# Value, up and down products of a gated cross-attention block, taken two by two

## The chip, the cores and the metric

The kernel runs on one core of a Trainium2 chip. The metric is the device time of one execution, in microseconds (us). Engines: TensorE (PE: products and transposes, its weight loads are shown as PEld), VectorE (DVE), ScalarE (ACT), GpSimd (POOL), SyncE (SP, which issues nearly all DMAs).

## The reference

For 32 sequences of 128 tokens, width 256, 16 heads of depth 16, hidden width 1024:

```python
x = x + tanh(g_xattn) * attention(value=ctx, key=ctx, query=layernorm(x), mask, Wq, bq, Wk, bk, Wv, bv, Wo, bo)
x = x + tanh(g_ffn) * ffn(layernorm(x))
# attention: softmax(q k^T / 4, masked keys) v, then Wo
# ffn: h = bitlinear(x, w_fc) + gate * (x v^T fast_b^T u^T); r = max(h, 0); bitlinear(r * r, w_proj)
# bitlinear(x, w) = x @ (clip(round(w / scale), -1, 1) * scale)^T, scale = mean |w| of a row
```

## The kernel before, in words

The 32 sequences are taken in 8 groups of 4 (SG = 4, so a group has two pairs). Products run in float32r with high and low halves (x = hi + lo, each product as hi*hi, lo*hi, hi*lo), while score products, mixes of values and transposes run in plain float32. The steps of the work are named, and each engine executes its part of one common list of steps in the list's order. The function period returns that list for one group g, as four blocks; a step is written (distance, name, arguments) and works on group g + distance, so that one pass of the list holds steps of the group's own attention, of the FFN of the groups g-1 and g-2, and of the projections of group g+1. The list runs for g = 0 and 1 (shortened at the start), g = 2, a loop for 3 to 5, g = 6 and 7 (shortened at the end), and tail() follows. The order of steps in the lists is written by hand; engines meet only at semaphores. An engine that waits holds up everything that stands behind in its queue.

A block b of the list begins with S1 (max_scores, L652): the scores of all heads of sequence b, into the four banks of bank_score. DVE takes the maximum in two halves (Max, take_max, L1033, each over 128x1024). Turn4 transposes the evicted mix of an earlier sequence, DVE divides by the denominators (Norm4, L1042), Turn2 (L711) transposes the result attn, ACT and DVE split it (AttnHigh, AttnLow), then comes S2 (exp_scores of PE, L674): the scores once more, less the maximum. S2 writes bank_score again, so it waits for both halves of Max:

```python
pe.wait_ge(max_taken, 2 * (n + 2))
```

Out (L717) is the output product, into columns 256 to 511 of bank_mix; DVE adds the residual (OutSum, out_sum, L1056, the sum is x1) and takes statistics. Shift (L669) transposes the maxima of sequence b into columns 0 to 127 of the same bank, after the sum made from the Out before it:

```python
need(pe, x1_made, SG * g + b - 1)
```

ACT copies the maxima (MaxRow), SP loads them into q_stack (ShiftLoad), and Mix (L689) multiplies probabilities and values, after which ACT evicts (Evict) and the next block begins.

Between these stand steps of other groups. XTurn, XProj and XVal use one bank, bank_x. XTurn (L609) transposes normalised x of the next group, XTHigh (ACT) and XTLow (DVE) split it; XProj (L621) are the query and key products. XVal (x_val, L639) is the value product of one sequence, six products of 128x256 into the left half of bank_x, and ValSum (val_sum, L1024) adds the bias and writes vals; each XVal waits for the ValSum before it. The FFN of a group has eight tiles: Up u (L752, five products of 128x512 into bank u % 2 of bank_f), Relu and the high half of the square on ACT (L905), Square on POOL (L1152), SqLow on DVE (L1091); Up u waits for Relu u-2. Down b (L769) is the down product of sequence b, 16 products into bank b % 2 of bank_f; DVE scales it (Gain, L1098), POOL adds it to the kept x1 (Sum), SP stores. Norm2, XNorm, XStats and Stats2 are DVE's normalisations. 

## Time and profile before

| | us |
|---|---|
| three runs, median | 481.88 |
| three runs, lowest to highest | 480.42 to 482.05 |
| the profiled execution | 484.59 |
| its span, as the profile shows it | 482.8 |
| first S1 of group 2 to first S1 of group 7 (five groups) | 252.13 |

The rows further down are from the profiled execution and count from the start of its span. In a timeline row stand the start, the time from the first instruction's start to the last one's end, engine, line, operation, what is written and read, and in brackets the idle time of the engine before it with what ended it. PE's rows overlap, as its products are pipelined; the distance from one start to the next is what a step takes from its successor. The groups' first S1 start at 31.58 (g = 0), 84.76, 141.18, 191.46, 242.01, 292.52, 343.05 and 393.31 us (g = 7); the tail begins at 439.53 us.

### The profile page before, as it was taken

Reading aid. Unit: us, or ns where it says so; the run is one execution under the profiler, and the core shown is the slowest. Engines: PE = TensorE matmul, PEld = TensorE weight load, DVE = VectorE, ACT = ScalarE, POOL = GpSimd, SP = SyncE. Lnnn points to the kernel's source line nnn. Section 1 sums busy time; section 2 is a strip of 40 time slices with the busy share of each in tenths; the row PEclk is TensorE's granted clock in tenths of the full one; section 3 lists DMA queues with packets and bytes.
Section 4 is the critical chain, followed back from the end, with each engine's and each line's share of the span. In section 5 each row is a group of like instructions: output and inputs, shape, how many; then the busy total and the mean of one; then the engine's idle time right before and its main releaser. Section 6 shows DMA issues by size and latency. Waiting matters only on the chain.

```text
span 482.8 us, 13127 instructions
## 1 busy us (share of the span) xinstructions
PE 432.6 (90%) x4968; PEld 357.0 (74%) x4968; DVE 294.4 (61%) x621; ACT 251.5 (52%) x407; POOL 182.4 (38%) x204
## 2 busy tenths in 40 slices
PE   2437989689999999999999999999999999898986
PEld 2325568567778878887889777987888788677985
DVE  6424546756686468656775668546965465556543
ACT  3131462134674468436764577347735682377724
POOL 6110142403353345343535153434424262235544
PEclk9855899668999999999999999999999999999999
DMA  6951021014110421034102410151112111300001
GB/s 195 271 148 46 8 82 25 24 29 130 25 46 19 117 90 38 21 65 146 30 22 56 149 37 22 38 161 39 30 30 84 31 42 24 92 3 2 24 30 37
DMA packets 31386, 30.31 MB, mean 63 GB/s; under 512 B 6108, under 2 KB 28628, under 8 KB 31340
## 3 DMA queue, kind: packets, MB, share of 16 engines
q1 hardware_dynamic: 31084, 29.16, 21.6%
q10 hardware_dynamic: 256, 0.52, 0.5%
q8 instruction: 30, 0.49, 0.5%
q14 instruction: 16, 0.13, 0.1%
HBM read 16.80 MB, written 4.21 MB: 44 GB/s over the span
## 4 chain that ended last, share of the span: by engine, by line
PE 77%; DVE 7%; issue 5%; ACT 5%; DMA 3%; POOL 1%; ACTq 1%; DVEq 0%; POOLq 0%
PE bank_f L764 11%; PE bank_x L636 8%; PE bank_score L665 7%; PE bank_mix L701 7%; PE bank_score L685 6%; PE bank_f L791 5%; PE bank_mix L576 5%; PE bank_f L792 5%; PE bank_x L576 5%; PE bank_f L576 4%; PE bank_mix L708 3%; PE bank_f L767 3%; ACT relu L909 2%; DMA q_stack<-qk 2%; PE bank_x L617 1%
## 5 line engine op out<-in xcount | busy, mean ns | idle before, releaser
L1156 POOL TENSOR_TENSOR square<-relu 128x512 f32<-128x512 f32 (+1 forms) x72 | 75.1, 1045 | 85.0 <-ACT relu L909 82.3
L1038 DVE TENSOR_REDUCE maxima<-bank_score 128x8 f32<-128x1024 f32 x64 | 78.0, 1220 | 46.6 <-PE bank_score L665 46.6
L867 ACT ACTIVATE probs<-bank_score 128x1024 f32<-128x1024 f32 x64 | 62.0, 1020 | 16.7 <-PE bank_score L685 16.7
L909 ACT ACTIVATE relu<-bank_f,fc_scale 128x512 f32<-128x512 f32 (+1 forms) x72 | 45.5, 632 | 31.7 <-PE bank_f L767 31.7
L1095 DVE TENSOR_TENSOR sq_lo<-square,sq_hi 128x512 fp32r<-128x512 f32 (+1 forms) x72 | 46.0, 651 | 22.6 <-POOL square L1156 22.6
L1162 POOL TENSOR_TENSOR kept<-y,kept 128x256 f32<-128x256 f32 x32 | 23.7, 742 | 88.3 <-DVE y L1101 88.2
L665 PE MATMUL bank_score<-k_stack,q_stack 17*128 17x128 f32 x1024 | 39.9, 294 | 14.2 <-DMA q_stack<-qk 13.8
L791 PE MATMUL bank_f<-pj_tern,sq_hi 128*128 128x256 f32 x200 | 50.4, 291 | 0.0
L665 PEld LDWEIGHTS bank_score<-k_stack,q_stack 17*128 17x128 f32 x1024 | 33.6, 196 | 22.4 <-DMA q_stack<-qk 14.2
L792 PE MATMUL bank_f<-pj_tern,sq_lo 128*128 128x256 f32 x200 | 48.4, 281 | 0.0
L764 PE MATMUL bank_f<-nt_hi,fc_tern 128*128 128x512 f32 (+1 forms) x144 | 46.4, 403 | 0.0
L914 ACT ACTIVATE sq_hi<-relu 128x512 fp32r<-128x512 f32 (+1 forms) x72 | 42.1, 585 | 2.3
L764 PE MATMUL bank_f<-nt_lo,fc_tern 128*128 128x512 f32 (+1 forms) x144 | 41.5, 370 | 0.0
L1140 POOL TENSOR_TENSOR res<-res,bias_o 128x256 f32<-128x256 f32 x32 | 22.9, 735 | 46.7 <-DMA res<-in_x 46.7
L685 PE MATMUL bank_score<-q_stack,k_stack 18*128 18x128 f32 x1024 | 39.4, 292 | 1.2 <-DVE maxima L1038 0.8
L685 PEld LDWEIGHTS bank_score<-q_stack,k_stack 18*128 18x128 f32 x1024 | 33.3, 194 | 9.5 <-issue 6.9
L875 ACT ACTIVATE mix_t<-bank_mix 128x512 f32<-128x512 f32 x32 | 19.2, 599 | 40.1 <-PE bank_mix L701 39.9
L791 PEld LDWEIGHTS bank_f<-pj_tern,sq_hi 128*128 128x128 f32 x200 | 37.7, 189 | 1.2 <-issue 0.7
L701 PE MATMUL bank_mix<-probs,vals 128*32 128x128 f32 x1024 | 35.4, 280 | 3.4 <-ACT max_rows L861 3.4
L792 PEld LDWEIGHTS bank_f<-pj_tern,sq_lo 128*128 128x128 f32 x200 | 37.8, 189 | 0.0
L880 ACT ACTIVATE at_hi<-bank_mix 128x256 fp32r<-128x256 f32 x32 | 12.1, 377 | 46.7 <-PE bank_mix L714 46.7
L701 PEld LDWEIGHTS bank_mix<-probs,vals 128*32 128x32 f32 x1024 | 26.8, 111 | 11.7 <-issue 7.1
(152 smaller groups left out, 872.0 us busy)
## 6 DMA issues: line engine op xcount, KB each, us to landing
x_in<-in_x SPq DMA_DIRECT2D x8, 512.0 KB, 3.9
c_in<-in_ctx_t SPq DMA_DIRECT2D x8, 512.0 KB, 4.7
res<-in_x SPq DMA_DIRECT2D x16, 256.0 KB, 2.8
out_x<-kept SPq DMA_DIRECT2D x16, 256.0 KB, 2.8
q_stack<-qk SPq DMA_DIRECT2D x112, 32.0 KB, 2.0
k_stack<-qk SPq DMA_DIRECT2D x112, 32.0 KB
q_stack<-max_rows SPq DMA_DIRECT2D x128, 2.0 KB
fc_in<-in_w_fc_t SPq DMA_DIRECT2D x1, 1024.0 KB, 7.2
```

Source lines behind the costliest of these rows:

```text
L576: mm = pe.matmul(dst, lhs, rhs, start=n == 0, stop=n == len(pairs) - 1)
L665: mm = pe.matmul(bank_score[:, r, j * SEQ:(j + 1) * SEQ], q_stack[rows, j, toks], k_stack[rows, j, toks], start=True, stop=True)
L685: mm = pe.matmul(bank_score[:, r, j * SEQ:(j + 1) * SEQ], k_stack[rows, j, toks], q_stack[rows, j, toks], start=True, stop=True)
L701: mm = pe.matmul(bank_mix[STRIP * j:STRIP * (j + 1), quarter * SEQ:(quarter + 1) * SEQ], vals[:, b, h, :], probs[:, h, :], start=True, sto ...
L764: pe.matmul(dst, fc_tern[:, k, hid], t[:, k, cols], start=n == 0, stop=False)
L791: pe.matmul(dst, sq_hi[:, u, toks], pj_tern[:, u, :], start=u == 0, stop=False)
L792: mm = pe.matmul(dst, sq_lo[:, u, toks], pj_tern[:, u, :], start=False, stop=u == HC - 1)
L867: act.activation(probs[:, 8 * t:8 * (t + 1), :].rearrange("p h t -> p (h t)"), bank_score[:, 2 * t:2 * t + 2, :].rearrange("p r n -> p (r ...
L909: act.activation(relu[:, u % 2, cols], bank_f[:, u % 2, 0:cols.stop - cols.start], ACT.Relu, scale=fc_scale[:, u:u + 1]).then_inc(relu_mad ...
L1038: dve.tensor_reduce(maxima[:, b, 0:HEADS].rearrange("p (j r) -> p r j", r=QUARTERS)[:, 2 * t:2 * t + 2, :], bank_score[:, 2 * t:2 * t + 2, ...
L1095: dve.tensor_tensor(sq_lo[:, u, cols], square[:, u % 2, cols], sq_hi[:, u, cols].bitcast(F32), ALU.subtract).then_inc(sq_lo_made, 1)
L1156: pool.tensor_tensor(square[:, u % 2, cols], relu[:, u % 2, cols], relu[:, u % 2, cols], ALU.mult).then_inc(square_made, 1)
```

## The change

Value products are taken in pairs of sequences: the step XVal now has a pair as its argument, runs the twelve products of two sequences into the two halves of bank_x, and one ValSum over 128x512 adds the bias to both and raises vals_made once (all waits on vals_made and v_projected count pairs). In the list, XVal 0 (pair 0 of the next group) stands in block 3 and XVal 1 in block 1, in place of single ones in blocks 3 (two), 0 and 1. The tiles of the up product stand as neighbours, 0 and 1, 2 and 3, 4 and 5, 6 and 7; the first pair moves behind Shift 2 and XProj 3, the third behind Shift 3, and Up 6 goes from the end of block 3 into block 0 (and the tail). Down 0 and 1 stand together in block 0, Down 2 and 3 together behind Shift 1 in block 1. In block 0 Turn2 goes ahead of Turn3. In group 0 the three single value products of block 0 become one pair.

```diff
@@ -67,32 +67,32 @@
         (0, "S1", 0),
         (-1, "Turn4", 2),
         (0, "Max", 0, 0), (-1, "Norm4", 2),
-        (-2, "Up", 7), (-2, "Relu", 7), (-2, "Square", 7),
-        (-1, "Turn3", 0), (-1, "NtHigh", 0),
-        (-1, "Turn2", 2), (-1, "AttnHigh", 2), (0, "Max", 0, 1), (-1, "AttnLow", 2),
-        (0, "XVal", 2), (-2, "SqLow", 6),
-        (-1, "S2", 3), (-1, "Exp", 3, 0), (-1, "Exp", 3, 1), (0, "ValSum", 2), (-1, "NtLow", 0),
+        (-2, "Up", 6), (-2, "Relu", 6), (-2, "Square", 6), (-2, "SqLow", 5),
+        (-2, "Up", 7),
+        (-1, "Turn2", 2), (-1, "AttnHigh", 2), (-2, "Relu", 7), (-2, "Square", 7), (0, "Max", 0, 1), (-1, "AttnLow", 2),
+        (-1, "Turn3", 0), (-1, "NtHigh", 0), (-2, "SqLow", 6),
+        (-1, "S2", 3), (-1, "Exp", 3, 0), (-1, "Exp", 3, 1), (-1, "NtLow", 0),
         (-1, "Out", 2), (-1, "OutSum", 2), (-2, "SqLow", 7),
         (1, "XTurn", 0),
         (0, "Shift", 0), (0, "MaxRow", 0), (0, "ShiftLoad", 0), (1, "XTHigh", 0), (1, "XTLow", 0),
-        (-2, "Down", 0),
+        (-2, "Down", 0), (-2, "Down", 1),
         (-1, "Mix", 3, 0), (-1, "Mix", 3, 1), (-1, "Evict", 3), (-2, "Gain", 0), (-2, "Sum", 0),
         (1, "XTurn", 1), (1, "XTHigh", 1), (1, "XTLow", 1), (0, "ResBias", 0),
-        (-2, "Down", 1), (-2, "Gain", 1), (-2, "Sum", 1),
+        (-2, "Gain", 1), (-2, "Sum", 1),
         (0, "StackQ", 1), (0, "StackK", 1), (-2, "Store", 0), (2, "XLoad"),
     ]
     block1 = [
         (0, "S1", 1),
         (-1, "Turn4", 3),
         (0, "Max", 1, 0), (-1, "Norm4", 3),
-        (-2, "Down", 2), (0, "Max", 1, 1),
+        (0, "XVal", 1), (0, "Max", 1, 1),
         (-1, "Turn2", 3), (-1, "AttnHigh", 3), (-1, "AttnLow", 3),
-        (0, "XVal", 3), (1, "CtxHigh"), (0, "ValSum", 3), (-2, "Gain", 2), (-2, "Sum", 2), (1, "CtxLow"),
+        (1, "CtxHigh"), (0, "ValSum", 1), (1, "CtxLow"),
         (0, "S2", 0), (0, "Exp", 0, 0), (0, "Exp", 0, 1),
         (-1, "Out", 3), (-1, "OutSum", 3), (-1, "Stats2", 1), (-1, "Rstd2", 1),
         (1, "XProj", 0), (1, "Bias", 0),
         (0, "Shift", 1), (0, "MaxRow", 1), (0, "ShiftLoad", 1), (0, "Load", 1),
-        (-2, "Down", 3), (-1, "Norm2", 1),
+        (-2, "Down", 2), (-2, "Down", 3), (-1, "Norm2", 1), (-2, "Gain", 2), (-2, "Sum", 2),
         (0, "Mix", 0, 0), (0, "Mix", 0, 1), (0, "Evict", 0), (-2, "Gain", 3), (-2, "Sum", 3), (-2, "Store", 1),
         (1, "XProj", 1), (1, "Bias", 1), (2, "CLoad"),
     ]
@@ -107,37 +107,32 @@
         (-1, "LowRank"), (-1, "LowHigh"), (0, "AttnLow", 0), (-1, "LowLow"),
         (0, "S2", 1), (0, "Exp", 1, 0), (0, "Exp", 1, 1), (1, "StackQ", 0),
         (0, "Out", 0), (0, "OutSum", 0), (2, "XStats"),
-        (-1, "Up", 0),
-        (0, "Shift", 2), (0, "MaxRow", 2), (0, "ShiftLoad", 2), (-1, "Relu", 0), (-1, "Square", 0), (2, "XRstd"),
-        (1, "XProj", 3), (1, "Bias", 3), (1, "StackK", 0), (-1, "SqLow", 0),
+        (0, "Shift", 2), (0, "MaxRow", 2), (0, "ShiftLoad", 2),
+        (1, "XProj", 3), (1, "Bias", 3), (1, "StackK", 0),
+        (-1, "Up", 0), (-1, "Relu", 0), (-1, "Square", 0), (2, "XRstd"),
+        (-1, "Up", 1), (-1, "Relu", 1), (-1, "Square", 1), (-1, "SqLow", 0),
         (0, "Mix", 1, 0), (0, "Mix", 1, 1), (0, "Evict", 1),
-        (-1, "Up", 1), (-1, "Relu", 1), (-1, "Square", 1),
     ]
     block3 = [
         (0, "S1", 3),
         (0, "Turn4", 1),
         (0, "Max", 3, 0), (0, "Norm4", 1),
         (-1, "Up", 2), (-1, "Relu", 2), (-1, "Square", 2),
+        (-1, "Up", 3),
+        (0, "Turn2", 1), (0, "AttnHigh", 1), (-1, "Relu", 3), (-1, "Square", 3), (0, "Max", 3, 1), (0, "AttnLow", 1), (-1, "SqLow", 1),
         (1, "XVal", 0),
-        (0, "Turn2", 1), (0, "AttnHigh", 1), (0, "Max", 3, 1), (0, "AttnLow", 1), (-1, "SqLow", 1),
-        (-1, "Up", 3), (-1, "Relu", 3), (-1, "Square", 3), (-1, "SqLow", 2), (1, "ValSum", 0),
-        (0, "S2", 2), (0, "Exp", 2, 0), (0, "Exp", 2, 1),
+        (0, "S2", 2), (0, "Exp", 2, 0), (0, "Exp", 2, 1), (-1, "SqLow", 2), (1, "ValSum", 0),
         (0, "Out", 1), (0, "OutSum", 1), (0, "Stats2", 0), (0, "Rstd2", 0), (-1, "SqLow", 3),
-        (-1, "Up", 4),
-        (0, "Shift", 3), (0, "MaxRow", 3), (0, "ShiftLoad", 3), (-1, "Relu", 4), (-1, "Square", 4), (1, "Load", 0),
-        (2, "XNorm"),
-        (-1, "Up", 5),
-        (0, "Mix", 2, 0), (0, "Mix", 2, 1), (0, "Evict", 2), (-1, "Relu", 5), (-1, "Square", 5), (-1, "SqLow", 4),
-        (0, "Norm2", 0),
-        (-1, "Up", 6), (-1, "Relu", 6), (-1, "Square", 6), (-1, "SqLow", 5),
-        (1, "XVal", 1), (1, "ValSum", 1),
+        (0, "Shift", 3), (0, "MaxRow", 3), (0, "ShiftLoad", 3), (1, "Load", 0),
+        (-1, "Up", 4), (-1, "Relu", 4), (-1, "Square", 4), (2, "XNorm"),
+        (-1, "Up", 5), (-1, "Relu", 5), (-1, "Square", 5), (-1, "SqLow", 4),
+        (0, "Mix", 2, 0), (0, "Mix", 2, 1), (0, "Evict", 2), (0, "Norm2", 0),
     ]
     if before == 0:
         block0 = [
             (0, "S1", 0),
-            (0, "Max", 0, 0), (0, "XVal", 0), (0, "ValSum", 0), (0, "Max", 0, 1), (0, "XVal", 1), (0, "ValSum", 1),
+            (0, "Max", 0, 0), (0, "XVal", 0), (0, "ValSum", 0), (0, "Max", 0, 1),
             (0, "Shift", 0), (0, "MaxRow", 0), (0, "ShiftLoad", 0),
-            (0, "XVal", 2), (0, "ValSum", 2),
             (1, "XTurn", 0), (1, "XTHigh", 0), (1, "XTLow", 0), (1, "XTurn", 1), (1, "XTHigh", 1), (1, "XTLow", 1),
             (0, "ResBias", 0), (2, "XLoad"),
         ]
@@ -168,6 +163,7 @@
 
     return [(-1, "Keep", 1),
             (0, "Turn4", 2), (0, "Norm4", 2),
+            (-1, "Up", 6), (-1, "Relu", 6), (-1, "Square", 6), (-1, "SqLow", 5),
             (-1, "Up", 7), (-1, "Relu", 7), (-1, "Square", 7),
             (0, "Turn3", 0), (0, "NtHigh", 0), (-1, "SqLow", 6),
             (0, "Turn2", 2), (0, "AttnHigh", 2), (0, "AttnLow", 2), (0, "NtLow", 0),
...
@@ -636,18 +632,22 @@
                     mm = pe.matmul(x_bank(g, 2 + m), w[:, which, k, cols], t[:, k, :], start=n == 0, stop=n == 3 * DC - 1)
                 mm.then_inc(qk_projected, 1)
 
-            def x_val(g, b):
-                if b == 0:
+            def x_val(g, pair):
+                if pair == 0:
                     pe.wait_ge(qk_biased, 2 * DC * (g + 1))
                     need(pe, w_split, 2)
-                elif b == 3 and not last_group(g):
+                elif not first_group(g) and not last_group(g):
                     pe.wait_ge(xt_lo_made, 2 * (g + 1) + 2)
                 else:
-                    pe.wait_ge(vals_made, SG * g + b)
-                toks = slice(b * SEQ, (b + 1) * SEQ)
-                split_product(bank_x[:, 0:D], [(t[:, k, toks], w[:, 2, k, :])
-                                               for w, t in ((w_hi, ct_hi), (w_lo, ct_hi), (w_hi, ct_lo)) for k in range(DC)]
-                              ).then_inc(v_projected, 1)
+                    if first_group(g):
+                        pe.wait_ge(xt_lo_made, 4)
+                    pe.wait_ge(vals_made, PAIRS * g + pair)
+                for n in range(2):
+                    toks = slice((2 * pair + n) * SEQ, (2 * pair + n + 1) * SEQ)
+                    mm = split_product(bank_x[:, n * D:(n + 1) * D],
+                                       [(t[:, k, toks], w[:, 2, k, :])
+                                        for w, t in ((w_hi, ct_hi), (w_lo, ct_hi), (w_hi, ct_lo)) for k in range(DC)])
+                mm.then_inc(v_projected, 1)
 
             def max_scores(g, b):
                 if b == 0:
...
@@ -1021,14 +1021,16 @@
                 dve.tensor_tensor(xt_lo[:, :, cols], x_bank(g, half).rearrange("p (c t) -> p c t", c=DC),
                                   xt_hi[:, :, cols].bitcast(F32), ALU.subtract).then_inc(xt_lo_made, 1)
 
-            def val_sum(g, b):
-                dve.wait_ge(v_projected, SG * g + b + 1)
-                if isinstance(g, int) and g == 0:
+            def val_sum(g, pair):
+                dve.wait_ge(v_projected, PAIRS * g + pair + 1)
+                if first_group(g):
                     dve.wait_ge(consts_made, 2)
                 else:
-                    need(dve, mix_done, 2 * (SG * (g - 1) + b + 1))
-                dve.tensor_tensor(vals[:, b, :, 0:DEPTH], bank_x[:, 0:D].rearrange("p (h d) -> p h d", h=HEADS),
-                                  bias_v[:, :].rearrange("p (h d) -> p h d", h=HEADS), ALU.add).then_inc(vals_made, 1)
+                    need(dve, mix_done, 2 * (SG * (g - 1) + 2 * pair + 2))
+                dve.tensor_tensor(vals[:, 2 * pair:2 * pair + 2, :, 0:DEPTH],
+                                  bank_x[:, :].rearrange("p (s h d) -> p s h d", s=2, h=HEADS),
+                                  bias_v[:, :].rearrange("p (h d) -> p h d", h=HEADS).unsqueeze(1).to_broadcast([P, 2, HEADS, DEPTH]),
+                                  ALU.add).then_inc(vals_made, 1)
 
             def take_max(g, b, t):
                 n = SG * g + b
```

## Rows read from the trace of the kernel before

**Rows 1.** The page, part 1: busy time of PE, share of the span, instructions.

```profile
...
PE 432.6 (90%) x4968; PEld 357.0 (74%) x4968; DVE 294.4 (61%) x621; ACT 251.5 (52%) x407; POOL 182.4 (38%) x204
...
```

**Rows 2.** Windows (busy by engine): group 1, groups 2 to 6, group 7.

```profile
...
core 0: us, PE busy (x) PEld busy (x) DVE busy (x) ACT busy (x) POOL busy (x), PEclk, DMA share, GB/s
...
84.76:141.18 56.42, 48.82 (x540) 39.38 (x540) 38.22 (x82) 27.08 (x44) 19.54 (x18) 0.82 0.18 49
141.18:393.31 252.13, 249.99 (x3042) 207.53 (x3041) 165.37 (x347) 149.13 (x241) 102.64 (x114) 1.00 0.23 61
393.31:439.53 46.22, 42.41 (x565) 34.97 (x565) 27.57 (x56) 24.48 (x40) 16.41 (x20) 1.00 0.13 36
...
```

**Rows 3.** Windows: the four blocks of one steady group.

```profile
...
242.01:255.49 13.48, 13.10 (x166) 11.09 (x165) 9.43 (x17) 7.63 (x13) 5.00 (x6) 1.00 0.11 26
255.49:268.02 12.53, 12.53 (x161) 10.95 (x160) 6.68 (x16) 4.83 (x7) 5.42 (x6) 1.00 0.37 99
268.02:280.04 12.02, 12.02 (x140) 9.23 (x140) 7.79 (x19) 7.97 (x13) 3.82 (x5) 1.00 0.36 108
280.04:292.52 12.48, 12.48 (x147) 10.20 (x147) 10.24 (x21) 9.43 (x16) 6.45 (x8) 1.00 0.12 27
...
```

**Rows 4.** Waits of PE, whole span: total, times, longest.

```profile
...
PE bank_mix L714 <- DVE attn L1048: 6.8, 5, 3.3
PE bank_mix L672 <- DVE x_and_norm L1060: 4.4, 9, 0.9
...
PE bank_x L576 <- DVE vals L1030: 0.8, 2, 0.5
...
```

**Rows 5.** Timeline of PE, end of one steady group and start of the next.

```profile
...
235.58 0.50 PE L576 MATMUL bank_mix<-w_hi,at_hi 128*128 128x256 f32 x2
...
236.40 0.63 PE L764 MATMUL bank_f<-nt_hi,fc_tern 128*128 128x512 f32 x2
...
237.57 0.27 PE L672 MATMUL bank_mix<-ident,maxima 128*128 128x128 f32 x1
237.60 0.71 PE L764 MATMUL bank_f<-nt_hi,fc_tern 128*128 128x512 f32 x2
...
238.94 1.08 PE L701 MATMUL bank_mix<-probs,vals 128*32 128x128 f32 x32
...
246.50 1.17 PE L685 MATMUL bank_score<-q_stack,k_stack 18*128 18x128 f32 x32
...
249.63 0.30 PE L672 MATMUL bank_mix<-ident,maxima 128*128 128x128 f32 x1 [0.36 <-DVE x_and_norm L1060]
...
253.00 0.66 PE L617 MATMUL bank_x<-ident,x_in 128*128 128x128 f32 x4
253.41 0.36 PE L791 MATMUL bank_f<-pj_tern,sq_hi 128*128 128x256 f32 x1
...
260.01 1.17 PE L685 MATMUL bank_score<-q_stack,k_stack 18*128 18x128 f32 x32
...
```

**Rows 6.** Chain that ended last: start, us, what; a value product.

```profile
...
282.96 0.71 PE bank_x L576 x6
...
```

**Rows 7.** Timeline of DVE, one steady group.

```profile
...
254.33 0.69 DVE L1021 TENSOR_TENSOR xt_lo<-bank_x,xt_hi 128x512 fp32r<-128x512 f32 x1 [1.72 <-ACT xt_hi L838]
...
287.11 0.42 DVE L1060 TENSOR_TENSOR x_and_norm<-bank_mix,res 128x256 f32<-128x256 f32 x1 [0.49 <-PE bank_mix L576]
...
291.49 1.55 DVE L1076 TENSOR_SCALAR x_and_norm<-x_and_norm,n_mean,n_rstd 128x256 f32<-128x256 f32 x2
...
```

**Rows 8.** Timeline of PE, block 1 of group 7: Out, then Shift.

```profile
...
411.74 0.51 PE L576 MATMUL bank_mix<-w_hi,at_hi 128*128 128x256 f32 x2
...
413.33 0.30 PE L672 MATMUL bank_mix<-ident,maxima 128*128 128x128 f32 x1 [0.61 <-DVE x_and_norm L1060]
...
```

**Rows 9.** Timeline of PE, block 2 of group 0: S1, then S2.

```profile
...
59.32 1.17 PE L665 MATMUL bank_score<-k_stack,q_stack 17*128 17x128 f32 x32
...
63.69 1.17 PE L685 MATMUL bank_score<-q_stack,k_stack 18*128 18x128 f32 x32 [0.79 <-DVE maxima L1038]
...
```

More of the change, by code:

```diff
@@ L611, in x_turn @@
                 if half == 0:
-                    need(pe, vals_made, SG * (g - 1) + 3)
+                    need(pe, vals_made, PAIRS * (g - 1) + 1)
                 elif not first_group(g):
@@ L626, in x_proj @@
                     pe.wait_ge(xt_lo_made, 2 * g + 2)
-                    need(pe, vals_made, SG * g)
+                    need(pe, vals_made, PAIRS * g)
                 elif not first_group(g):
@@ L692, in mix @@
                 if t == 0:
-                    pe.wait_ge(vals_made, n + 1)
+                    pe.wait_ge(vals_made, PAIRS * g + b // 2 + 1)
                     if b == SG - 1 and last_group(g):
@@ L772, in down @@
                 if bank == "x":
-                    pe.wait_ge(vals_made, SEQS)
+                    pe.wait_ge(vals_made, PAIRS * GROUPS)
                 elif bank == "score":
@@ L842, in ctx_high @@
                 act.wait_ge(c_loaded, 16 * (g + 1))
-                need(act, v_projected, SG * g)
+                need(act, v_projected, PAIRS * g)
                 act.activation(ct_hi[:, :, :], c_in[:, :, :], ACT.Copy).then_inc(ct_hi_made, 1)
```

## The prediction

> **What bounds the kernel now.** I read the page's first part, then the busy times by stretch, then the list of waits of TensorE (PE), then its timeline. PE is busy for 432.6 us of a span of 482.8 us, more than any other engine [rows 1]. By stretch it is plainer: in the five steady groups (141.18 to 393.31 us, 50.4 us each) PE is busy for 249.99 of 252.13 us at a granted clock of 1.00, that is 2.4 GHz, while VectorE (DVE) is busy for two thirds [rows 2]. One steady group splits into four blocks of 13.48, 12.53, 12.02 and 12.48 us, each beginning with a score product S1; in the last three PE has no idle time at all, in the first 0.38 us [rows 3]. So in a steady group whatever PE does or waits for is the time, and a wait that comes new is added in full. Waits of PE total few microseconds; the ones that bear on this change are those of Shift (L672) for the sum x1 and of Turn2 (L714) for attn [rows 4].
>
> A timeline shows more than the idle column. I take from the start of a step to the start of the next, which also counts the time that PE spends switching. An output product Out (235.58) takes 0.82 us to the next step. An Up (tile of the up product) between Out and Shift takes 1.17 us (236.40 to 237.57); an Up between Shift and Mix takes 1.34 us (237.60 to 238.94) [rows 5]. The work is the same; 0.17 us is the price of a run of float32r products standing between plain float32 steps, for entering and leaving it.
>
> **What is saved.** Counting float32r runs (Up, Down, XVal, XProj, Out, LowRank without another kind between) in the step lists gives 20 in a group before and 15 after: block 0 goes from 5 to 3, each other block from 5 to 4. Five runs at 0.17 us are 0.85 us a group. Against it stand four new neighbours: Mix directly before S1 (twice), Turn3 before S2, XTurn before S1. No row of a steady group shows these. Bounds: 0, as Mix to XTurn has no visible price, and 0.10 us each, somewhat over half of the 0.17. I take 0.10, since S1 and Mix are tiled and entered at that price from an Up; saved are then 0.45 us a group, with 0.85 as the other end. The Trainium skill (TensorEngine Tiling, Key Properties) says that changing the tiling mode drains TensorE; S1 and Mix are tiled differently, so by it Mix before S1 costs the drain (the sum as I have it), and by the lower bound 0.2 us a group less.
>
> The products themselves stay: a value product of one sequence takes 0.71 us [rows 6], and four still run in a group. The paired addition ValSum takes about 0.69 us, as XTLow does on the same bank and shape [rows 7], in place of two shorter ones; DVE has the room (6.68 us busy in block 1 [rows 3]), and where it now stands nobody waits for it. The first two waits of XVal for ValSum in group 0 (0.8 us [rows 4]) disappear. The DMA queue on SP gets its orders in the same sequence, and no block gives it less time than its issues take now; Store, ShiftLoad and the stacks are costed at nothing, hidden behind the longer group.
>
> **What is added.** (a) **Shift behind Out, blocks 2 and 3.** Shift of sequence b waits for x1_made of sequence b-2 (L671), which is the sum that DVE makes from the Out just before it. Today an Up 0 or Up 4 lies between and hides that. The change moves those Ups behind Shift. Where nothing lies between today, Out starts at 411.74 and Shift at 413.33 after an idle 0.61 us on x1 [rows 8]: 1.59 us against 0.82, so 0.77 us each. Behind the waiting Shift stand XProj 3, the Ups, Mix; all of PE's queue. Two such waits: 1.54 us a group (1.2 by the idle column alone).
>
> (b) **S2 in block 1.** S2 waits for both halves of the maximum of the S1 before it (L680), and DVE makes these with Norm4 between them. Where PE has too little to do, S1 starts at 59.32 and S2 at 63.69, released by the maxima: 4.37 us [rows 9]. Today S2 of block 1 starts 260.01 - 255.49 = 4.52 us after S1, covered by Down 2 and one value product. A Down takes 2.07 us with its switches (253.41 to 255.49, the block's end) [rows 5, 3]. Without Down 2 and with one more value product, PE is ready at 4.52 - 2.07 + 0.71 = 3.2 us. Besides, Down 1 no longer stands between XTurn 1 and S1. XTLow starts 1.33 us after XTurn (253.00 to 254.33) and takes 0.69 us, and Gain 1 follows in DVE's queue [rows 5, 7]: free at 2.3 us. S1 now starts 0.5 us after XTurn, and its 1.10 us and a hand-over of 0.2 us make the scores ready at 1.8 us. So the maximum starts 0.5 us late, S2 comes at 4.9 us, and the wait, shared by Turn2 and S2, is 1.65 us (1.15 if DVE is free at once).
>
> (c) **Block 0.** S2 comes today after 246.50 - 242.01 = 4.49 us. SqLow 5, some 0.6 us, now stands between the two halves of the maximum, so 4.37 becomes 5.0. DVE may also be late for the first half: from OutSum in block 3 to the end of Norm2 it needs 5.93 us (287.11 to 291.49 + 1.55) [rows 7]; block 3 is shorter by an Up, and I get 0 to 0.45 us. I take S2 at 5.2 us. Then S2 1.10 and Out to Shift 1.59 us; from Shift to the block's end 255.49 - 249.63 = 5.86 us today [rows 5], about 5.75 with one run less and XTurn before S1. Together 13.6 us for 13.48: the longer wait for the maxima replaces today's waits for ValSum and x1.
>
> Blocks, in sum: block 0 +0.1; block 1 +0.71 (value product) - 0.1 + 1.65 = +2.25; block 2 +0.77 - 0.17 + 0.10 = +0.7; block 3 +0.77 - 1.17 (Up 6 left) - 0.17 + 0.10 = -0.5. That is +2.5 us a steady group, 12.5 us for five.
>
> **The ends.** Group 7 (46.22 us [rows 2]) has the same block 1 without XTLow: about +1.2; its tail loses the Up that hid the eviction ahead of Turn4: about +0.8 in all. I put +2 (0.5 to 3). Groups 0 and 1 run in part at a lower clock (0.82 in group 1 [rows 2]) and wait for DVE anyway (3.3 us at Turn2 [rows 4]); there a value product leaves the way of S2 in block 0 of group 1, some 0.7 us at 2.4 GHz and up to twice that at 1.2 GHz, and the waits for ValSum go: -2 (-3 to 0). The sum is 12.5 us: 484.59 us of the profiled execution become 497.1. That execution was 2.7 us over the median of 481.88, so on the median: 494.4 us.
>
> Bounds for a steady group: least -0.85 + 1.2 + 1.15 - 0.5 = +1.0, most +3.2. With the ends at theirs, +2.5 to +19 us, 484.4 to 501. All low ends at once is unlikely, and I start at 486.
>
> **The rivals.**
> - *PE's new waits are slack* (faster). If a group were paced by something outside PE's queue, the waits (a) and (b) would only take the place of others, and the saved switches and the first groups would remain: 5 x 0.85 + 2 = 6.3 us less, 475.6 us. It decides from the point where a group holds over 3.2 us of idle PE time that could be given up. Against: PE idles 2.1 us in all five steady groups, 0.43 us each [rows 2]. 5 in 100.
> - *Wait (b) is hidden* (little change). If DVE begins the maximum in block 1 early and S2 is not held, only (a) is left and part of it is paid by the switches: +0.85 us a group, 4 us in all, 486 us, and with (a) at its low end within 0.5% of before, about 484. For: today's S2 in block 1 comes 0.15 us later than rows 9 need. Against: the 3.2 us of cover against 4.37. 12 in 100, 7 of them within 0.5%.
> - *The clock falls* (slower still). The granted clock was lower in group 1, where PE waited 3.3 us at one place [rows 2, 4]. If block 1's waits did that in each steady group, a group would cost some 56.4 us like group 1 instead of 50.4: 512 us or more. Against: group 7 holds the wait of 0.61 us at a clock of 1.00 [rows 2, 8]. 3 in 100.
>
> **How the numbers follow.** My forecast (a and b both paid) has 80 in 100. All of it and the clock's case, and 5 of the second rival's 12, are slower by over 0.5%: 88. Within 0.5%, about what a measurement of this kernel can tell from no change, 7; faster 5. The range 486 to 501 us leaves out the faster and unchanged cases and the clock's.
>
> **What would show it.** In blocks 2 and 3 of the changed kernel Shift stands 1.6 us behind Out with an idle of about 0.6 us on x1; in block 1 S2 starts 4.4 to 4.9 us after S1, with Turn2 waiting for attn and S2 for the maxima; the second Up of a pair takes 1.17 us where it follows the first; steady groups last about 53 us. I am wrong if PE stays free of idle time there, if the groups stay at 50 us, or if the granted clock in 141 to 400 us leaves 1.00.

## The result, and the profile after

The changed kernel takes 502.73 us (median of 4 runs, 499.52 to 504.32), the kernel before beside it 481.19 (480.42 to 482.05): a ratio of 1.0436 [1.0397, 1.0476], slower. The forecast was 494.4 us, at most 501. The profiled execution took 504.27 us, its span is 502.5 us against 482.8.

The page's first part, the counterpart of [rows 1]:

```profile
PE 431.1 (86%) x4968; PEld 359.6 (72%) x4968; DVE 293.8 (58%) x605; ACT 249.8 (50%) x407; POOL 184.8 (37%) x204
```

The busy times by stretch, the counterpart of [rows 2]: the five steady groups, then group 7.

```profile
137.86:410.19 272.33, 254.74 (x3045) 212.73 (x3041) 165.86 (x338) 148.22 (x241) 105.00 (x114) 0.98 0.21 56
410.19:457.40 47.21, 42.03 (x568) 35.08 (x564) 28.86 (x55) 24.71 (x42) 17.60 (x21) 1.00 0.13 36
```

Here lies the whole difference: 272.33 us for 252.13. PE's idle time in it has grown from 2.14 to 17.59 us, and its busy time by 4.75 us, though its work is the same. A longer busy time for the same products means a lower clock, and the granted clock of the stretch is 0.98. From the first S1 to group 2, 106.74 us pass instead of 109.60; from group 7's first S1 to the last product 88.41 instead of 85.61: 2.9 us less and 2.8 us more. The 2.9 us are no more than scatter may give: runs 2 and 3 below have the same steps until group 2 begins, and took 105.73 us there (granted clock 0.85) and 109.30 us (0.82) in their one profiled execution each.

Blocks, as in [rows 3]: first block 1 of group 3, then the four blocks of group 4.

```profile
205.45:221.61 16.16, 15.07 (x166) 12.94 (x166) 7.48 (x17) 5.41 (x9) 5.46 (x6) 0.89 0.36 98
246.47:260.72 14.25, 13.13 (x167) 11.29 (x163) 10.17 (x16) 8.09 (x14) 5.85 (x6) 1.00 0.09 25
260.72:275.30 14.58, 13.49 (x167) 11.62 (x166) 7.48 (x17) 5.41 (x9) 5.49 (x6) 1.00 0.38 103
275.30:288.15 12.85, 12.08 (x140) 9.44 (x139) 7.17 (x19) 8.18 (x14) 2.56 (x4) 1.00 0.28 82
288.15:300.15 12.00, 11.39 (x145) 9.40 (x141) 8.99 (x20) 8.06 (x14) 7.22 (x9) 1.00 0.11 24
```

Every block now has idle time of PE. The list of its waits, as in [rows 4] (sum in us, times, longest), for the five steady groups alone:

```profile
PE bank_mix L672 <- DVE x_and_norm L1062: 8.0, 15, 0.8
PE bank_score L685 <- DVE maxima L1040: 7.5, 10, 0.8
PE bank_mix L714 <- DVE attn L1050: 2.0, 5, 0.4
```

Shift for x1, S2 for the maxima, Turn2 for attn: the three that the prediction named, 17.5 us in sum, which is all of the idle time. In the kernel before, the same list of these groups has 1.7 us of Shift alone.

But block 1 of group 3 is 1.6 us longer than that of group 4, with the same waits. PE's timeline of both (group 3, then group 4):

```profile
209.02 0.44 PE L714 MATMUL bank_mix<-ident,attn 128*128 128x128 f32 x2 [0.39 <-DVE attn L1050]
210.15 1.17 PE L685 MATMUL bank_score<-q_stack,k_stack 18*128 18x128 f32 x32 [0.69 <-DVE maxima L1040]
211.26 0.66 PE L572 MATMUL bank_mix<-w_hi,at_hi 128*128 128x256 f32 x2
...
212.57 1.05 PE L632 MATMUL bank_x<-xt_hi,w_hi 128*128 128x512 f32 x2
...
264.29 0.44 PE L714 MATMUL bank_mix<-ident,attn 128*128 128x128 f32 x2 [0.39 <-DVE attn L1050]
265.42 1.17 PE L685 MATMUL bank_score<-q_stack,k_stack 18*128 18x128 f32 x32 [0.69 <-DVE maxima L1040]
266.53 0.50 PE L572 MATMUL bank_mix<-w_hi,at_hi 128*128 128x256 f32 x2
...
267.34 0.63 PE L632 MATMUL bank_x<-xt_hi,w_hi 128*128 128x512 f32 x2
```

Up to the end of S2 both are alike; then XProj's pair of products takes 1.05 us in one group and 0.63 in the other. Cut into short stretches, group 3's block 1 shows the granted clock:

```profile
209.40:211.20 1.80, 1.11 (x33) 0.98 (x32) 1.62 (x3) 1.33 (x2) 0.30 (x1) 1.00 0.11 30
211.20:214.90 3.70, 3.70 (x19) 3.16 (x13) 1.09 (x5) 1.94 (x2) 2.76 (x3) 0.54 0.22 50
214.90:221.60 6.70, 6.70 (x73) 5.74 (x71) 1.58 (x4) 1.43 (x3) 1.68 (x3) 1.00 0.60 175
```

S2 still ran at 2.4 GHz; Out and XProj 0 behind it, to 214.9 us, nearly all at 1.2 GHz, and what follows at 2.4 GHz again. Before the clock fell PE had waited 0.39 and 0.69 us in that block. The fall happens in block 1 of groups 3, 5 and 6, not of groups 2 and 4, and nowhere else in the five groups: 16.16, 16.17 and 16.25 us against 14.67 and 14.58, so a fall costs 1.57 us, 4.7 us in all. That is PE's longer busy time.

### The profile page after: what moved, and what is told of

Read it like the earlier page. It is cut to its first block, busy times and chain, and to the rows that moved or that the text cites. A ratio compares the mean times of both kernels' runs of the same rounds, so it can differ in the third digit from the quotient of the medians.

```text
span 502.5 us, 13087 instructions
## 1 busy us (share of the span) xinstructions
PE 431.1 (86%) x4968; PEld 359.6 (72%) x4968; DVE 293.8 (58%) x605; ACT 249.8 (50%) x407; POOL 184.8 (37%) x204
## 4 chain that ended last, share of the span: by engine, by line
PE 62%; DVE 15%; issue 9%; POOL 4%; ACT 3%; DMA 3%; ACTq 1%; DVEq 0%; SPq 0%; POOLq 0%
PE bank_x L632 8%; PE bank_f L764 6%; PE bank_score L685 6%; PE bank_score L665 5%; PE bank_mix L572 5%; DVE maxima L1040 5%; PE bank_f L791 5%; PE bank_mix L701 5%; PE bank_f L792 5%; PE bank_f L572 3%; POOL square L1158 2%; PE bank_x L572 2%; DVE sq_lo L1097 2%; DMA q_stack<-qk 2%; DVE x_and_norm L1078 2%
## 5 line engine op out<-in xcount | busy, mean ns | idle before, releaser
L1158 POOL TENSOR_TENSOR square<-relu 128x512 f32<-128x512 f32 (+1 forms) x72 | 77.2, 1074 | 102.8 <-ACT relu L909 92.5
L1097 DVE TENSOR_TENSOR sq_lo<-square,sq_hi 128x512 fp32r<-128x512 f32 (+1 forms) x72 | 50.3, 711 | 39.3 <-POOL square L1158 39.2
L791 PE MATMUL bank_f<-pj_tern,sq_hi 128*128 128x256 f32 x200 | 49.1, 286 | 0.0
L685 PEld LDWEIGHTS bank_score<-q_stack,k_stack 18*128 18x128 f32 x1024 | 32.6, 190 | 19.0 <-issue 11.1
L764 PE MATMUL bank_f<-nt_hi,fc_tern 128*128 128x512 f32 (+1 forms) x144 | 44.4, 389 | 0.0
L1134 POOL TENSOR_TENSOR ct_lo<-c_in,ct_hi 128x1024 fp32r<-128x1024 f32 x8 | 19.3, 2414 | 40.1 <-ACT ct_hi L844 40.1
```

The lines of the kernel that those rows point to most:

```text
L685: mm = pe.matmul(bank_score[:, r, j * SEQ:(j + 1) * SEQ], k_stack[rows, j, toks], q_stack[rows, j, toks], start=True, stop=True)
L764: pe.matmul(dst, fc_tern[:, k, hid], t[:, k, cols], start=n == 0, stop=False)
L791: pe.matmul(dst, sq_hi[:, u, toks], pj_tern[:, u, :], start=u == 0, stop=False)
L1097: dve.tensor_tensor(sq_lo[:, u, cols], square[:, u % 2, cols], sq_hi[:, u, cols].bitcast(F32), ALU.subtract).then_inc(sq_lo_made, 1)
L1158: pool.tensor_tensor(square[:, u % 2, cols], relu[:, u % 2, cols], relu[:, u % 2, cols], ALU.mult).then_inc(square_made, 1)
```

## The experiments

Theory: three new waits cost the time, those of Shift (a), of block 1 (b) and of block 0 (c), and the falls of the clock in block 1 follow from (b). Rival: pairing itself costs. The table holds what the traces showed, the mean blocks of the five steady groups among it (from S1 to S1), and counts the falls of the clock in these groups. Blocks and falls are those of one profiled execution of each kernel; how many falls the other executions had is not on record. "Ratio" is against the kernel before on the same chip, whose median was 481.2 to 482.1 us.

| run | us, median | ratio, 95% | block 0 | 1 | 2 | 3 | falls |
|---|---|---|---|---|---|---|---|
| kernel before | 481.19 | | 13.38 | 12.53 | 12.03 | 12.48 | 0 |
| changed kernel | 502.73 | 1.0436 [1.0397, 1.0476] | 14.14 | 15.56 | 12.80 | 11.96 | 3 |
| 1 Down 2 back | 492.41 | 1.0234 [1.0195, 1.0273] | 14.12 | 13.24 | 12.78 | 11.96 | 0 |
| 2 Up 0, Up 4 back | 505.41 | 1.0516 [1.0464, 1.0567] | 16.38 | 14.61 | 11.83 | 11.65 | 5 |
| 3 both | 493.90 | 1.0246 [1.0198, 1.0294] | 15.77 | 13.22 | 11.82 | 11.65 | 2 |
| 4 values of pair 1 twice | 500.30 | 1.0391 [1.0362, 1.0420] | 14.13 | 14.63 | 12.81 | 11.97 | 0 |
| 5 Down 2, Up 0 | 489.00 | 1.0145 [1.0087, 1.0204] | 14.14 | 13.22 | 11.83 | 12.48 | 0 |
| 6 Down 2, DVE's order | 488.14 | 1.0137 [1.0052, 1.0221] | 13.47 | 13.23 | 12.78 | 11.97 | 0 |
| 7 3 and DVE's order | 483.07 | 1.0012 [0.9980, 1.0043] | 14.11 | 13.21 | 11.83 | 11.65 | 0 |
| 8 3 and SqLow 5 | 482.77 | 1.0024 [0.9988, 1.0059] | 14.19 | 13.24 | 11.82 | 11.66 | 0 |
| 9 SqLow 5 alone | 500.79 | 1.0380 [1.0328, 1.0431] | 13.54 | 16.17 | 12.79 | 11.97 | 5 |
| 10 values alone | 486.10 | 1.0077 [1.0051, 1.0103] | 13.57 | 13.24 | 12.03 | 12.49 | 0 |
| 11 run 7, XNorm earlier, Relus later | 476.69 | 0.9884 [0.9846, 0.9921] | 13.51 | 13.21 | 11.83 | 11.22 | 0 |
| 12 before, DVE's order | 486.38 | 1.0093 [1.0057, 1.0128] | 13.41 | 12.53 | 12.02 | 13.21 | 0 |

**1, Down 2 back.** In block 1, with Down 3 left behind Shift 1:

```diff
-        (0, "XVal", 1), (0, "Max", 1, 1),
+        (-2, "Down", 2), (0, "XVal", 1), (0, "Max", 1, 1),
```

> The changed kernel with Down 2 alone put back ahead of XVal in block 1 (Down 3 stays behind Shift 1). Theory 'new waits': PE is busy up to 5.3 us after S1 and the maxima are ready at 4.7, so the two waits of block 1 (0.39 us at Turn2 and 0.7 at S2) vanish; block 1 goes from 15.6 us on average to about 13.4, the granted clock stays at 1.00 in all five steady groups, a group loses about 2.2 us, and with group 7 the time goes from 502.7 to about 490. Theory 'the clock drops for another reason' (the run of transposes, Out and XProj itself): the waits vanish, but three of five groups still show a clock of 0.9 in block 1, and the time is about 496. Rival 'pairing itself costs' (two values in one bank and addition, two Ups in a row): 500 to 503, since values and Ups are paired as before.

Block 1 of group 3, a row by stretch:

```profile
203.35:216.61 13.26, 13.26 (x167) 11.66 (x166) 7.39 (x17) 5.31 (x9) 5.42 (x6) 1.00 0.35 89
```

No idle time, a clock of 1.00, 13.24 us on average, which is the kernel before's 12.53 and the 0.71 us of the moved value product: 10.3 us less in all for one step moved, with values and Ups in pairs as before. The rival's 500 to 503 is out.

**4, the value products of pair 1 run twice** (the same values written again, 1.42 us more work for PE in block 1):

```diff
-                for n in range(2):
+                for n in (0, 1, 0, 1) if pair == 1 and not first_group(g) else (0, 1):
```

> The changed kernel, where PE runs the twelve products of XVal 1 twice in every group but the first (1.42 us more work in block 1; the result is the same). Theory 'the wait of block 1 is idle time that any work can fill, and the clock falls because PE waits': the extra work takes the place of 1.1 us of waits, S2 still starts 4.7 to 5.0 us after S1, and the drops of the clock (1.5 us each in three of five groups) go away: 497 to 503, no longer than without the extra work. If the waits can be filled but the clock falls anyway: 505 to 506. Rival 'PE is bound by its own work in block 1': 1.42 us more in each group, 512 to 514.

The same block:

```profile
203.02:217.63 14.61, 14.61 (x179) 13.01 (x178) 7.49 (x17) 5.32 (x9) 5.49 (x6) 1.00 0.33 87
```

The extra work fills what was idle (14.63 us on average, as the 14.62 of the two undisturbed groups), and without idle time the clock stays at 1.00 in all five groups. More work made the kernel no slower. With run 1, where the waits are gone in another way, this shows that the falls of the clock in block 1 hang on PE's waits there, and not on Out or XProj, which run as before in both.

**2, Up 0 and Up 4 back between Out and Shift.**

```diff
+        (-1, "Up", 0),
         (0, "Shift", 2), (0, "MaxRow", 2), (0, "ShiftLoad", 2),
...
-        (-1, "Up", 0), (-1, "Relu", 0), (-1, "Square", 0), (2, "XRstd"),
+        (-1, "Relu", 0), (-1, "Square", 0), (2, "XRstd"),
```

and the same for Up 4 and Shift 3.

> The changed kernel with Up 0 and Up 4 alone put back between Out and Shift (their Relu, Square and all else stay). Theory 'new waits': Out to Shift is covered by the Up, 1.59 us of Out become 0.82 in blocks 2 and 3, less one split run of float32r products (0.17 us each): 1.2 us a group, with groups 0, 1 and 7 about 9 us, so about 493.5. Block 1 keeps its waits and its drops of the clock. Rival 'the wait for x1 is slack' (the time is given back later in the group, at the maxima of the next block): 500 to 503. Rival 'bursts of Ups are what costs': 501 to 503 as Relu and Square still come in the same order.

A miss. Blocks 2 and 3 became 0.97 and 0.31 us shorter, but block 0 2.24 us longer. DVE's timeline from the sum of block 3 (240.66) to the second half of the maximum in block 0, then PE's S2 that waits for it, then the clock:

```profile
240.66 0.42 DVE L1064 TENSOR_TENSOR x_and_norm<-bank_mix,res 128x256 f32<-128x256 f32 x1 [0.79 <-PE bank_mix L574]
...
246.54 1.21 DVE L1042 TENSOR_REDUCE maxima<-bank_score 128x8 f32<-128x1024 f32 x1
...
248.38 1.22 DVE L1099 TENSOR_TENSOR sq_lo<-square,sq_hi 128x512 fp32r<-128x512 f32 x1
249.52 1.21 DVE L1042 TENSOR_REDUCE maxima<-bank_score 128x8 f32<-128x1024 f32 x1
```

```profile
250.79 1.17 PE L687 MATMUL bank_score<-q_stack,k_stack 18*128 18x128 f32 x32 [1.39 <-DVE maxima L1042]
```

```profile
251.00:254.60 3.60, 3.60 (x43) 3.06 (x39) 2.18 (x6) 2.13 (x3) 0.23 (x1) 0.62 0.00 0
```

From the sum's start to the end of the second maximum DVE works 10.1 us in one row, without an idle column in between. PE reached block 0's S1 0.9 us sooner after the sum than in the changed kernel, and found DVE not ready: S2 waits 1.39 us instead of 0.76, and the clock falls in block 0 in all five groups (in block 1, with its waits as before, in none). The five groups take 272.37 us, as the changed kernel's 272.33.

**3, both edits.**

> Both edits together: Down 2 ahead of XVal in block 1, Up 0 and Up 4 between Out and Shift. Theory 'new waits': the gains add, about 12.5 and 9 us, and the time is about 481, that of the kernel before, although values are still taken in pairs. If the two waits share one time that is given back only once, 488 to 490. If the pairing itself costs: over 495.

Missed for the same reason: block 1 is mended, block 0 is 15.77 us. S2 waits 1.40 to 1.50 us there in every group, yet the clock falls in only two of the five. Group 4 with the fall takes 16.47 us, groups 3 and 5 without it 15.56 and 15.58, so in block 0 a fall costs 0.9 us.

**5, Up 0 without Up 4** (run 1 with the first half of run 2's edit).

> Down 2 ahead of XVal in block 1 and Up 0 between Out and Shift in block 2; Up 4 stays behind Shift in block 3. Theory 'DVE takes back what block 3 gives': in the trace with both Ups moved, block 2 became 1.03 us shorter and stayed so, while block 3 became 0.3 us shorter and block 0 1.3 to 2.2 us longer, because DVE has 9.6 to 10 us of work in one row from the sum of block 3 to the end of the second maximum of block 0, and PE then waits for it. With Up 0 alone: block 2 at 11.83, blocks 3 and 0 as with Down 2 alone (12.0 and 14.3), 51.3 us a group, and 492.4 - 1.03 x 7 = 485 us. Rival 'each wait of Shift is slack, whatever the block': 491 to 494.

Block 2's gain is 0.95 us over run 1 and stays; blocks 0 and 1 do not move. But block 3 grew by 0.52 us, which I had not foreseen. The list of PE's waits has a new line:

```profile
PE bank_mix L709 <- ACT mix_t L876: 2.3, 5, 0.5
```

PE's queue had become shorter ahead of it than ACT's, where Relu 0 and Relu 1 stand ahead of the eviction that Turn4 needs.

**9, SqLow 5 behind the second half of the maximum**, the one edit:

```diff
-        (-2, "Up", 6), (-2, "Relu", 6), (-2, "Square", 6), (-2, "SqLow", 5),
+        (-2, "Up", 6), (-2, "Relu", 6), (-2, "Square", 6),
...
-        ... (0, "Max", 0, 1), (-1, "AttnLow", 2),
+        ... (0, "Max", 0, 1), (-1, "AttnLow", 2), (-2, "SqLow", 5),
```

> The changed kernel with one edit: SqLow 5 behind the second half of the maximum in block 0 instead of ahead of it. Theory 'DVE's row is what S2 of block 0 waits for': its S2 comes 0.6 us earlier (4.9 instead of 5.5 us after S1), the 0.77 us of wait there nearly vanish, block 0 goes from 14.1 to 13.5, and block 1 keeps its waits and drops of the clock: 502.7 - 0.6 x 7 = 498.5 us. Rival 'it is moved, not saved' (SqLow 5 then delays the sum of block 0, for which Shift waits): 501 to 503.

Blocks 0 and 1 of group 4:

```profile
244.57:258.21 13.64, 13.12 (x167) 11.28 (x163) 9.54 (x16) 7.81 (x14) 5.97 (x6) 1.00 0.11 26
258.21:274.37 16.16, 15.07 (x166) 12.83 (x166) 7.49 (x17) 5.41 (x9) 5.72 (x7) 0.89 0.35 97
```

Block 0 lost its 0.6 us as the theory said. The time followed only in part, by the medians 1.9 us of the 4.2 forecast, and the two intervals overlap: block 1, not touched, now shows the fall in all five groups instead of three. Five times 0.6 us saved and two more falls at 1.57 us are -3.0 and +3.1; the five groups of the profiled execution take 272.39 us, as before the edit.

**8, the same edit on run 3.**

> The kernel with Down 2, Up 0 and Up 4 put back (493.9 us, block 0 at 15.1 to 16.5 us), with SqLow 5 behind the second half of the maximum in block 0 and Norm2 where it was. SqLow 5 stood for 1.22 us between the maxima there: S2 of block 0 comes about 1.2 us earlier, its drop of the clock goes away with the shorter wait (0.2 us left), block 0 is 14.0 us, 51.0 us a group, 484 to 486 us. If the drop stays: 488 to 490. Rival 'SqLow 5 only moves its 1.2 us behind the maxima and delays the sum': 491 to 494.

DVE's two halves of the maximum now follow each other with only Norm4 between:

```profile
242.43 1.21 DVE L1042 TENSOR_REDUCE maxima<-bank_score 128x8 f32<-128x1024 f32 x1
...
244.27 1.22 DVE L1042 TENSOR_REDUCE maxima<-bank_score 128x8 f32<-128x1024 f32 x1
```

1.84 us from one start to the next, where run 2 has 2.98: 11.1 us less than run 3 (7.75 of them in the five groups) by one DVE instruction of about 1.2 us moved, and 1.2 us below the forecast. With it the kernel stands at the kernel before.

**6 and 7, DVE's order**: SqLow 5 as in run 9, and Norm2 of block 3 ahead of SqLow 4; on run 1, and on run 3.

> Down 2 ahead of XVal in block 1, and DVE's order alone changed at two places: Norm2 of block 3 ahead of SqLow 4 (for which it waited with its reciprocal root ready), and SqLow 5 behind the second half of the maximum in block 0. Theory 'DVE's row from block 3 to block 0 is what S2 of block 0 waits for': the first maximum starts 0.5 us earlier, the second another 0.6 us, the wait of 0.77 us at S2 vanishes, block 0 goes from 14.27 to 13.4 or 13.5, block 1 to 3 stay: 492.4 - 0.8 x 6 = 487 to 488 us. Rival 'the order only moves the wait' (SqLow 5, 6 then delay the sum of block 0 and Shift waits): block 0 at 14.0 or more and 491 to 493.

As forecast: block 0 falls by 0.65 us to 13.47.

> All of it: Down 2 ahead of XVal, Up 0 and Up 4 between Out and Shift, Norm2 ahead of SqLow 4, SqLow 5 behind the second maximum. Values, and six of the eight Ups, still in pairs. Theory: no wait of block 1 to 3 is left, block 0 has at most 0.5 us; blocks of 13.4 to 13.9, 13.2, 11.85 and 11.65 us make 50.2 to 50.6 us a group as before, and the first groups keep the 3.3 us that pairing the values saves them: 476 to 480 us. Rival 'pairing costs by itself' (longer bursts of Squares on POOL beside DVE): 485 or more.

Three us above the forecast, and no better than run 8: Norm2's place brought nothing on top of SqLow 5's. Turn4's wait for the eviction is there as in run 5, and block 0 keeps waits of 0.2 to 0.4 us for attn, the maxima and x1.

**10, the values alone in pairs**, all else ordered as in the kernel before (in the list, against the kernel before; the functions of the value product and its sum are those of the changed kernel):

```diff
-        (0, "XVal", 2), (-2, "SqLow", 6),
+        (-2, "SqLow", 6),
...
-        (0, "XVal", 3), (1, "CtxHigh"), (0, "ValSum", 3),
+        (0, "XVal", 1), (1, "CtxHigh"), (0, "ValSum", 1),
...
-        (1, "XVal", 1), (1, "ValSum", 1),
```

> The kernel before with the value products alone in pairs: pair 0 in block 3 where XVal 0 stood, pair 1 in block 1 where XVal 3 stood; Ups, Downs, Turn2 and DVE's other steps stand as before. Theory 'only the new waits cost, not the pairing': block 0 has a value product less and S2 waits for the maxima in its place (13.4 us), block 1 is 0.7 us longer (13.25), block 3 loses its second value product and gains it in the pair (12.5): 51.2 us a group, 3.5 us more in five groups, and the first groups 2 to 3 us less: 481 to 483. Rival 'a pair costs by itself': 486 or more.

The time is the rival's, the blocks are the theory's. A steady group takes 51.33 us where 51.2 were forecast: block 1 is longer by the moved product, blocks 2 and 3 are what they were, and block 0, which lost that product, did not become shorter but 0.19 us longer (13.57 for 13.38), since PE waits there instead:

```profile
PE bank_score L687 <- DVE maxima L1042: 3.7, 5, 0.8
PE bank_mix L716 <- DVE attn L1052: 1.9, 5, 0.5
```

What did not show was the saving of 2 to 3 us in the first groups: 110.07 us from the first S1 to group 2, for 109.60 before. With the scatter of 3.6 us between runs 2 and 3 one execution can't tell whether pairing the values saves anything there. In spite of waits of 0.27 to 0.49 us for attn and 0.69 to 0.79 us for the maxima in each block 0, the clock stayed at 1.00 here.

**11, everything, and XNorm earlier**: run 7, with XRstd and XNorm directly behind XStats in block 2, and the Relus of Up 1 and Up 5 behind the evictions. The two moves were not run apart. Of block 2:

```diff
-        (0, "Out", 0), (0, "OutSum", 0), (2, "XStats"),
+        (0, "Out", 0), (0, "OutSum", 0), (2, "XStats"), (2, "XRstd"), (2, "XNorm"),
...
-        (-1, "Up", 1), (-1, "Relu", 1), (-1, "Square", 1), (-1, "SqLow", 0),
-        (0, "Mix", 1, 0), (0, "Mix", 1, 1), (0, "Evict", 1),
+        (-1, "Up", 1), (-1, "SqLow", 0),
+        (0, "Mix", 1, 0), (0, "Mix", 1, 1), (0, "Evict", 1), (-1, "Relu", 1), (-1, "Square", 1),
```

> The kernel with Down 2, Up 0, Up 4, Norm2 and SqLow 5 put in better places (483.1 us, 50.9 us a group) and two moves more: XRstd and XNorm directly behind XStats in block 2, where DVE is idle for 2.9 us, and the Relu of Up 1 and of Up 5 behind the eviction of the mix. Theory 'what is left is ACT's and DVE's order': the wait of 0.46 us of Turn4 in block 3 for the eviction vanishes, DVE's row from block 3 to block 0 is 2.1 us shorter, so that the waits of 0.2 and 0.26 us for attn and the maxima vanish and Shift's 0.36 us falls or stays: blocks of 13.6 to 13.9, 13.2, 11.8 and 11.2 us, about 50 us a group, 476 to 479. Rival 'a group is bound by something else': 482 to 484.

The four blocks of a steady group, and the only wait of PE left in the five:

```profile
236.93:250.57 13.64, 13.06 (x167) 11.28 (x163) 9.07 (x16) 8.64 (x15) 5.97 (x7) 1.00 0.10 26
250.57:263.77 13.20, 13.20 (x166) 11.59 (x165) 7.39 (x17) 5.32 (x9) 5.45 (x6) 1.00 0.35 95
263.77:275.60 11.83, 11.82 (x140) 9.31 (x139) 7.58 (x19) 7.47 (x12) 3.17 (x5) 1.00 0.39 108
275.60:286.89 11.29, 11.29 (x145) 9.21 (x141) 9.53 (x20) 8.14 (x13) 6.56 (x7) 1.00 0.13 29
```

```profile
PE bank_mix L674 <- DVE x_and_norm L1064: 2.6, 5, 0.5
```

476.69 us, 0.9884 [0.9846, 0.9921] of the kernel before: with pairs, and nearly every wait that they uncover covered again, the kernel is faster. A group takes 49.8 us, 0.65 us less than before: PE is busy for 246.13 us of the five groups instead of 249.99, 0.77 us less in each for the same products, and idle for 0.12 us more. That the 0.77 us are the saved switches is argued and not shown apart; they lie within the 0.45 to 0.85 us of the prediction.

**12, the kernel before with DVE's order alone** (XRstd, XNorm and Norm2 as in run 11).

> The kernel before with nothing but DVE's and POOL's order altered: XRstd and XNorm directly behind XStats in block 2, Norm2 ahead of SqLow 4 in block 3; values, Ups and Downs as in the kernel before. It tells whether the 476.7 us of the last kernel come from the pairs with their waits covered, or from the order of DVE that any kernel could have had. Theory 'PE is busy throughout before, and DVE's order frees nothing but Shift's 0.36 us in block 0': 50.0 to 50.4 us a group, 480 to 482. Rival 'the order of DVE alone gives it': 476 to 478.

Neither: it is slower, 1.0093 [1.0057, 1.0128] of the kernel before. The rows are block 3 of group 4, XNorm on DVE, then Turn2 on PE:

```profile
281.04 2.82 DVE L1013 TENSOR_SCALAR x_in<-x_in,x_mean,x_rstd 128x256 f32<-128x256 f32 x4 [1.50 <-POOL x_rstd L1123]
```

```profile
286.27 0.44 PE L712 MATMUL bank_mix<-ident,attn 128*128 128x128 f32 x2 [0.95 <-DVE attn L1046]
```

XNorm waits 1.50 us for POOL's x_rstd and then runs for 2.82 us, beside two Squares of POOL (2.16 in the kernel before, 1.38 in the changed kernel), so the maximum and attn of block 3 come late. Run 11's gain is thus not this order of DVE by itself; the same move helps one order of PE's steps and hurts another. The later Relus of run 11 were not tried in the kernel before.

## Why the prediction missed

- **The waits, in place**: (a), (b) and (c) are there, released by what the text named. Block 2 cost 0.77 us (0.7 in the sum), block 3 gained 0.52 (0.5).
- **(b), block 1**: S2 starts 4.70 us after S1 (4.9 forecast), and without the fall of the clock the block costs 2.09 us (2.25 in the sum). Run 1 gives the wait back.
- **The clock, the step that failed**: it was a rival at 3 in 100, as all or nothing, 56.4 us for every group as in group 1, and left out of the range. The prediction named its own sign of being wrong, a granted clock that leaves 1.00 in the steady groups, and it stands at 0.98. What the traces show is Out and XProj 0 alone at 1.2 GHz behind the two waits of block 1, 1.57 us each time, and not in every group. With three falls it is 4.7 of the 7.7 us that the five groups exceed the sum; without them the time would be about 498.0 us (an estimate: 502.73 less 4.7), inside the range, and run 4, whose profiled execution has no fall, took 500.30. That group 7 had held a wait of 0.61 us at 1.00 [rows 2, 8] was taken as evidence against, and was none for block 1.
- **(c), block 0, mis-sized**: forecast +0.1 us, measured +0.76 (14.14 for 13.38), five times 0.66 us over the sum. SqLow 5 stands between the maxima as said. In group 4 each of the three terms is longer: S2 comes 5.50 us after S1 (5.2 in the sum), Shift 1.77 us after Out (1.59), the block's end 5.88 us behind Shift (5.75). Shift still waits 0.36 us for x1, as it did before, and the wait for ValSum that the text let go is not in the kernel before's list of these groups. These rows are of group 4's block 0 in the changed kernel:

```profile
248.26 1.21 DVE L1040 TENSOR_REDUCE maxima<-bank_score 128x8 f32<-128x1024 f32 x1
...
250.09 0.68 DVE L1097 TENSOR_TENSOR sq_lo<-square,sq_hi 128x512 fp32r<-128x512 f32 x1
250.69 1.22 DVE L1040 TENSOR_REDUCE maxima<-bank_score 128x8 f32<-128x1024 f32 x1
...
252.16 1.44 DVE L1097 TENSOR_TENSOR sq_lo<-square,sq_hi 128x512 fp32r<-128x512 f32 x1
```

  The maximum starts 1.8 us after S1 (246.47), 0.5 us later than S1's 1.10 us and the hand-over of 0.2 us would have it, a little over the 0 to 0.45 us allowed, and SqLow 6 takes 1.44 us beside POOL's Square, with only NtLow between it and the sum that Shift waits for.
- **(a), and what a cover gives back.** The sum added each wait for Shift in full, and in blocks 2 and 3 that is what it cost. It does not follow that a cover gives each back: run 5 has the time of block 2 back, but in run 2 DVE's row from block 3's sum to the maxima takes it again in block 0.
- **The ends**: group 7 and the tail cost 2.8 us (2 forecast). The first groups gave 2.9 (2), but with 105.73 and 109.30 us for the same steps in runs 2 and 3 that agreement may be luck.
- **The saved switches**: 0.65 to 0.77 us a group, from run 11, in the forecast's bounds. Of the four new neighbours at 0.10 us each, Mix to S1, which the list has twice, has no visible price: 1.01 us from start to start, as from Mix to XTurn or, in the kernel before, to Up. XTurn to S1 takes 0.59 us where XTurn to Down took 0.41, and Turn3 to S2 hides behind the wait for the maxima. The drain that the prediction weighed for Mix before S1 is no added cost in these rows.

## What to carry to other kernels

Where the bounding engine is full, a step moved away from a wait is worth the wait it covered, so list for each step that moves which wait it hides and how far the producer's row reaches. Shortening the bounding engine's queue at one place only helps if the next engine's row, here DVE's from the sum to the next maxima, is shorter too; look for the operation in that row that could stand behind the result instead of ahead of it. After an edit, count falls of the granted clock by block before judging the edit: they hid a saving in run 9, and in run 2 they moved from one block to another and made part of its loss.

## What the runs showed of the hardware

- **The clock.** Waits of 0.39 and 0.69 us in one block preceded a fall to 1.2 GHz in three groups of five, then in all five when only block 0 had become shorter (run 9), and in none when block 0 itself had the fall (run 2). Waits of the same size in block 0 of run 10 brought none, and a wait of 1.40 to 1.50 us in block 0 brought one in two groups of five (run 3). No steady group of a run shows it twice. What decides within this was not settled. The Trainium skill (TensorE: Matmul & The Clock Gate, Part 1: The HAM clock gate) says that the clock has two levels and follows how busy TensorE has been recently; the falls behind waits, and their absence in runs 1 and 4, agree.
- **DVE beside POOL.** In the changed kernel's steady groups it goes by which of the two starts first. A SqLow that starts while a Square runs, as at 252.16 above, ends 0.54 or 0.55 us after that Square and takes 1.32 to 1.44 us (five cases). One that starts first, as at 250.09, takes the 0.68 us that it takes alone, and the Square is longer, 1.32 to 1.46 us for 1.04 (nine cases). These are POOL's rows of the same time, whose spans are rough:

```profile
250.36 1.32 POOL L1158 TENSOR_TENSOR square<-relu 128x512 f32<-128x512 f32 x1 [2.50 <-ACT relu L909]
252.01 1.04 POOL L1158 TENSOR_TENSOR square<-relu 128x512 f32<-128x512 f32 x1 [0.34 <-ACT relu L909]
```

  XNorm takes 1.38 us without a Square and up to 2.82 in a steady group with two, while a half of the maximum takes 1.21 to 1.23 in every case. The Trainium skill (GPSIMD Engine Reference, Specifications) says that GpSimd shares its SBUF interfaces with VectorE, contended by DVE instructions with two SBUF inputs or in a mode with two ports; SqLow reads two such operands and agrees, and the maximum, which reads bank_score in PSUM, is not slowed.
